# Head weights, context rows and the second attention's two matrices asked for later

## The edit

The head weights' transfer goes behind the last piece of the key weights. TensorE's eight products on them go behind the first projection, and VectorE's two operations behind the first value tile. The two matrices `wq1` and `wk1` are asked for behind the fifth staged piece (index 4) rather than behind the third. The groups of context rows move two pieces later.

```diff
+W1_BEHIND = NK
-ROW_TILES = {4: (0, 2), 5: (2, 4), 6: (4, 6), 7: (6, 8), 8: (8, SLOT_TILE), DOWN_PIECE: (SLOT_TILE, NF)}
+ROW_TILES = {6: (0, 2), 7: (2, 4), 8: (4, 6), 9: (6, 8), 10: (8, SLOT_TILE), DOWN_PIECE: (SLOT_TILE, NF)}
...
-            sp.dma_start(s.w_h[:, :, :], a["whT"]).then_inc(head_in, 16)
             for i, rows_of in enumerate(WK_PIECES):
                 sp.dma_start(w_raw[:, 0, rows_of, :], a["wkT"][:, rows_of, :]).then_inc(wk_in[i], 16)
                 for k in range(rows_of.start, rows_of.stop):
                     sp.dma_start(c_raw[:, 0, k, 0:CHUNKS[0][1]], a["ctxT"][:, k, 0:CHUNKS[0][1]]).then_inc(first_in[k], 16)
+            sp.dma_start(s.w_h[:, :, :], a["whT"]).then_inc(head_in, 16)
...
-                if k == 1:
-
-                    dve.wait_ge(head_in, 16)
-                    dve.wait_ge(head_turned, 1)
-                    s.link(dve, nc.vector.scalar_tensor_tensor(out=s.w_h[:, :, :], ...
-                    nc.vector.tensor_scalar(s.w_h[:, :, 16:24], s.w_h[:, :, 16:24], TAU, None, ALU.mult).then_inc(head_ready, 1)
...
                 take(use)
+                if use == ("V", 0, 0):
+                    dve.wait_ge(head_in, 16)
+                    dve.wait_ge(head_turned, 1)
+                    s.link(dve, nc.vector.scalar_tensor_tensor(out=s.w_h[:, :, :], ...
+                    nc.vector.tensor_scalar(s.w_h[:, :, 16:24], s.w_h[:, :, 16:24], TAU, None, ALU.mult).then_inc(head_ready, 1)
...
             s.keep_clock(pe, Y_BANK, WARM_START)
+            project_first()
             pe.wait_ge(eps_ready, 3)
             pe.wait_ge(head_in, 16)
             for k in range(NK):
                 mm = pe.matmul(ps[:, SUM_BANK, 0:24], head_ones, s.w_h[:, k, :], start=k == 0, stop=k == NK - 1)
             mm.then_inc(head_turned, 1)
-            project_first()
...
             for i in range(STAGE_SLOTS):
                 s.stage(sp, i)
-            sp.dma_start(wq1[:, :, :], a["wq1"]).then_inc(w1_in, 16)
-            sp.dma_start(wk1[:, :, :], a["wk1"]).then_inc(w1_in, 16)
...
                 sp.wait_ge(piece_lo, i - STAGE_SLOTS + 1)
                 s.stage(sp, i)
+                if i == W1_BEHIND:
+                    sp.dma_start(wq1[:, :, :], a["wq1"]).then_inc(w1_in, 16)
+                    sp.dma_start(wk1[:, :, :], a["wk1"]).then_inc(w1_in, 16)
```

More of the change, by code:

```diff
@@ L666, in vector @@
                                         ALU.subtract).then_inc(wk_lo_ready, 1)
-                if k == 1:
-                    dve.wait_ge(head_in, 16)
-                    dve.wait_ge(head_turned, 1)
-                    s.link(dve, nc.vector.scalar_tensor_tensor(out=s.w_h[:, :, :], in0=ps[:, SUM_BANK, 0:24].unsqueeze(1).to_broadcast([128, NK, 24]),
-                                                               scalar=-1.0 / D, in1=s.w_h[:, :, :], op0=ALU.mult, op1=ALU.add))
-                    nc.vector.tensor_scalar(s.w_h[:, :, 16:24], s.w_h[:, :, 16:24], TAU, None, ALU.mult).then_inc(head_ready, 1)
                 dve.wait_ge(first_hi_ready, k + 1)
@@ L734, in vector @@
                 take(use)
+                if use == ("V", 0, 0):
+                    dve.wait_ge(head_in, 16)
+                    dve.wait_ge(head_turned, 1)
+                    s.link(dve, nc.vector.scalar_tensor_tensor(out=s.w_h[:, :, :], in0=ps[:, SUM_BANK, 0:24].unsqueeze(1).to_broadcast([128, NK, 24]),
+                                                               scalar=-1.0 / D, in1=s.w_h[:, :, :], op0=ALU.mult, op1=ALU.add))
+                    nc.vector.tensor_scalar(s.w_h[:, :, 16:24], s.w_h[:, :, 16:24], TAU, None, ALU.mult).then_inc(head_ready, 1)
                 if use == ("K", 0, KG - 1):
```

## What the kernel has to compute

```python
x = x + tanh(g_xattn[0]) * L0_xattn(layernorm(x), ctx, Wq, Wk, Wv, Wo)   # 16 heads, 4 key heads, depth 96
x = x + tanh(g_ffn[0])   * L0_ffn(layernorm(x), ...)    # 4 streams of 128, mixed by a Sinkhorn matrix (50 double steps)
x = x + tanh(g_xattn[1]) * L1_xattn(layernorm(x), ctx, Wq, bq, Wk, bk)   # one head, depth 512
x = x + tanh(g_ffn[1])   * L1_ffn(layernorm(x), W_gate, W_up, W_down)    # 512 -> 1376 -> 512
```

## The kernel as it stood

| what | before |
|---|---|
| median of 3 runs | 277.15 us (276.55 to 278.39) |
| the profiled execution's own time | 275.88 us |
| its span, slowest core (core 2) | 274.1 us |
| spans of the 8 cores | 271.6 to 274.1 us |
| PE busy | 251.1 us (92%) |
| DVE busy | 166.9 us (61%) |
| ACT busy | 154.9 us (57%) |
| POOL busy | 126.7 us (46%) |
| chain that ended last, by engine | PE 59%, DMA 11%, ACT 10%, DVE 8%, POOL 7% |
| bytes moved on the hardware queue | 27.83 MB |

### Its profile

How to read it: one execution, slowest core, us unless ns; L and a number is a source line. 1 busy time by engine, 2 the same in 40 slices (tenths; PEclk the granted TensorE clock), 3 DMA queues, 4 the chain that set the end, 5 groups by cost and what they waited for, 6 DMA issues and landing times.

```text
span 274.1 us, 3846 instructions; the slowest of 8 cores (271.6 to 274.1 us)
## 1 busy us (share of the span) xinstructions
PE 251.1 (92%) x1322; PEld 211.8 (77%) x1322; DVE 166.9 (61%) x483; ACT 154.9 (57%) x315; POOL 126.7 (46%) x85
## 2 busy tenths in 40 slices
PE   7999999999999999999999938599399699999995
PEld 7999999997889888888896623499144587866795
DVE  2777335634779595794443578888888654474221
ACT  4577745263277775875988546435554535375120
POOL 8254583467038343643443033958369800066500
PEclk9999999999999999999999965555589999999999
DMA  6986331009400000000000059894694116700001
GB/s 155 276 283 218 115 98 32 0 0 289 172 0 2 0 0 0 5 0 2 0 1 1 2 140 296 280 348 177 219 290 160 48 41 183 231 0 2 0 0 30
DMA packets 9834, 28.06 MB, mean 102 GB/s; under 512 B 1448, under 2 KB 4080, under 8 KB 9432
## 3 DMA queue, kind: packets, MB, share of 16 engines
q1 hardware_dynamic: 9816, 27.83, 32.4%
HBM read 27.62 MB, written 0.20 MB: 102 GB/s over the span
## 4 chain that ended last, share of the span: by engine, by line
PE 59%; DMA 11%; ACT 10%; DVE 8%; POOL 7%; SPq 2%; issue 2%; ACTq 0%; DVEq 0%
PE ps L144 11%; PE ps L146 10%; PE ps L145 10%; DMA t_raw<-in_wgT 6%; PE ps L852 4%; DMA a_raw<-in_ctxT 3%; PE ps L907 3%; PE ps L904 3%; PE ps L905 3%; POOL t_halves L1195 2%; POOL t_gate_lo L1195 2%; POOL t_up_lo L1195 2%; DMA t_rows<-in_wgT 2%; PE ps L1631 1%; PE ps L1629 1%
## 5 line engine op out<-in xcount | busy, mean ns | idle before, releaser
L510 POOL TENSOR_TENSOR a_early<-a_p,a_early 128x400 fp32r<-128x400 f32 x29 | 33.5, 1155 | 47.8 <-ACT a_early L623 47.7
L708 DVE TENSOR_REDUCE a_maxima<-ps 100x1 f32<-100x384 f32 (+1 forms) x64 | 34.5, 556 | 10.3 <-PE ps L852 9.3
L1195 POOL TENSOR_TENSOR t_halves<-t_raw,t_halves 128x1024 fp32r<-128x1024 f32 (+2 forms) x9 | 22.8, 2551 | 33.1 <-ACT t_halves L1221 28.0
L632 ACT ACTIVATE a_p<-ps 128x400 f32<-128x400 f32 (+1 forms) x52 | 26.1, 501 | 14.5 <-PE ps L146 14.0
L623 ACT ACTIVATE a_early<-a_p 128x400 fp32r<-128x400 f32 (+1 forms) x52 | 27.5, 530 | 0.0
L852 PE MATMUL ps<-a_k_hi,a_q_hi 96*100 96x384 f32 (+1 forms) x64 | 22.3, 352 | 1.0 <-DVE a_maxima L708 0.8
L692 DVE TENSOR_TENSOR a_k_lo<-ps,a_k_hi 96x384 fp32r<-96x384 f32 (+3 forms) x24 | 13.4, 558 | 13.5 <-ACT a_k_hi L554 13.3
L489 POOL TENSOR_TENSOR a_wq_lo<-a_raw,a_wq_hi 128x1536 fp32r<-128x1536 f32 x4 | 14.0, 3506 | 15.4 <-ACT a_wq_hi L589 15.4
L729 DVE TENSOR_TENSOR a_early<-a_p,a_early 128x400 fp32r<-128x400 f32 (+1 forms) x23 | 13.2, 575 | 12.4 <-ACT a_early L623 12.2
L1502 PE MATMUL ps<-t_raw 128*128 128x512 f32 x32 | 16.4, 677 | 4.4 <-DVE t_factors_u L1335 4.4
L144 PE MATMUL ps<-a_wkv_hi,a_early 128*128 128x384 f32 (+2 forms) x58 | 20.2, 349 | 0.0
(11 more groups left out here) (313 smaller groups left out, 680.4 us busy)
## 6 DMA issues: line engine op xcount, KB each, us to landing
a_raw<-in_wqT SPq DMA_DIRECT2D x4, 768.0 KB, 7.0
a_raw<-in_woT SPq DMA_DIRECT2D x1, 3072.0 KB, 13.1
t_rows<-in_ctx SPq DMA_DIRECT2D x5, 512.0 KB, 6.8
t_raw<-in_ctxT SPq DMA_DIRECT2D x3, 722.0 KB, 7.8
t_raw<-in_wgT SPq DMA_DIRECT2D x3, 688.0 KB, 7.8
a_raw<-in_ctxT SPq DMA_DIRECT2D x8, 192.0 KB, 7.6
t_raw<-in_wdT SPq DMA_DIRECT2D x1, 1536.0 KB, 9.4
t_rows<-in_wuT SPq DMA_DIRECT2D x2, 688.0 KB, 6.0
```

The costliest lines, as they stand in the source:

```text
L510: nc.gpsimd.tensor_tensor(low, of, high.bitcast(F32), ALU.subtract).then_inc(p_lo_ready, 1)
L632: nc.scalar.activation(p[0:n, g % P_RING, :], ps[0:n, SCORE_BANKS[g % S_BANKS], 0:GT], ACT.Exp, scale=scale).then_inc(exp_done, 1)
L708: nc.vector.tensor_reduce(maxima[:, i * G + g, c:c + 1], ps[0:T, turn_bank(use), 0:CHUNKS[c][1]], AX.X, ALU.max).then_inc(rough_max, 1)
L1195: nc.gpsimd.tensor_tensor(low, of, high.bitcast(F32), ALU.subtract).then_inc(piece_lo, 1)
```

## Measured

The kernel now needs 1.5% more time.

The changed kernel took 282.86 us in the median of four runs (280.32 to 284.71), the kernel before 277.68 us (276.55 to 278.39) in the same set. The ratio is 1.0152 with a 95% interval of 1.0086 to 1.0217: slower by 1.5%. It leaves out the execution of 284.71 us, a slow one (over 1.5% above the fastest of the four). The profiled execution took 280.32 us, the least of the four, with a span of 278.5 us on its slowest core.

What follows compares the result with a forecast made beforehand. The prediction took the staging of pieces to set the end in the middle of the kernel. It summed +0.3 us at the start and -0.9 in the middle to 276.5 us after 277.15, range 274.9 to 278.6.

Steps and rivals of the forecast that it cites:

- The later head weights cost 0 to +0.5 us at the start: Start: first wait begins about 0.4 us earlier, eight small products behind the first projection cost about 0.9 us, partly absorbed.
- The matrices, asked for at about 176 us, should land near 185.5 us: Middle, staging queue: the two matrices, 2 MB, go behind the fifth piece and land near 185.5 us.
- The early pieces find a free queue: Middle, staging: early pieces no longer queue behind the matrices; the fifth took 8.35 us from issue to use before.
- From the landing the bias products take twice 6.96 us, the combining products 16.38 us: Middle, TensorE: 64 bias products end about 199.4 us, combining products about 215.8 against 212.7 before.
- ScalarE's copy and diagonals end 2.0 us behind the combining products, at 217.8 us, and 0.9 us of gain is kept: Middle, ScalarE: last copy and five diagonals end near 217.8 us, keeping about 0.9 of the possible 1.6 us.
- The pieces set the end, and the pair products can begin at most 1.6 us sooner: Middle: pair products waited for GpSimd until 217.47 us; the Sinkhorn chain's end at 214.93 limits the gain to about 1.6.
- GpSimd's waits become shorter: Middle, staging: GpSimd stood idle 4.68 us before one split; early pieces with a free queue were to relieve this.
- The strongest way to the other side: Matrices land at 188 us, mixing ends 1.2 us later, clock rises later: 279.0 us; slower by over 1% had chance 0.09.

Runs made afterwards that it cites:

- the two kernels that were to hold it: Kernel before with matrices moved alone, 8 of 64 bias products, extra TensorE products: ratio 1.0201; the same with GpSimd's three diagonals made by ScalarE: 1.0177.

## Review

### Why the prediction was wrong

The forecast was 276.5 us after 277.15, a small gain, and the kernel became 1.5% slower. The main cause of the measured loss is the late place of the second attention's two matrices in the queue. Asked for at 176 us rather than at 161, they let the first products on them begin at 184.8 to 189.3 us rather than at 174.8 to 178.8. TensorE has a fixed chain behind the landing: 13.8 us of bias products (the matrices times the biases), 15.4 to 17.0 of combining products (the matrices times each other), 2.0 of small products and 1.75 of pair products (those of the stream mixing, on the diagonals that GpSimd and ScalarE scale by the Sinkhorn result). Before, that chain had a wait of 4 to 11 us in it, for the 64th Sinkhorn half step, and its combining products ended 1.9 to 3.2 us ahead of the Sinkhorn result. The change used up that wait and more. The same two transfers also delayed the staged pieces behind them, and GpSimd's chain with them. Moved alone, the two transfers made the kernel 1.52% slower, as the whole change did. Put back, with all else of the change kept, they left 0.9991 of the time before. And when TensorE's chain alone was held to start at 187 to 191 us, with no transfer moved, the kernel lost 1.64%.

Point by point, as the prediction put it:

- *The later head weights cost 0 to +0.5 us at the start.* Right. The head weights' move alone measured 0.9999 (0.9978 to 1.0020). The eight products took 0.96 us behind the first projection, as the estimate of 0.9 said, and later waits absorbed them.
- *The matrices, asked for at about 176 us, should land near 185.5 us.* This is the first step that failed. On the slowest core they were in at 189.30 us. The prediction gives no rate. From the issue of the fifth piece (0.7 MB) at 176.1 us, it and the matrices behind it (2.1 MB) would need about 300 GB/s to be in at 185.5, by an estimate from their sizes. The windows of the slowest core show 235 GB/s from 176 to 182 us and 304 from 182 to 188. Cores 1, 3, 5 and 7 had the matrices at 184.8 to 185.8, as estimated, cores 0, 2, 4 and 6 at 188.3 to 189.3, and the time is that of the slowest core. From 176 to 182 us the first four moved 330 to 371 GB/s each and the other four 203 to 257. The Trainium skill, HBM Reference, section Specifications (TRN2), gives about 358 GB/s for each of two cores that stream at once; all eight streamed here, and the trace shows no such even share.
- *The early pieces find a free queue.* They did, and GpSimd's fifth split ended at 184.6 to 186.5 us rather than 186.1 to 189.5. But the windows of the slowest core show the price: from 170 to 176 us the queue moved 75 GB/s, against 300 before (core 2). The next piece may only be asked for when a slot is free, so no piece could fill that time. The matrices filled it in the kernel before. About 1.35 MB, (300 - 75) GB/s x 6 us, was not moved then and had to be moved behind the fifth piece.
- *From the landing the bias products take twice 6.96 us, the combining products 16.38 us.* Right to 0.5 us: 13.81 and 16.87 us.
- *ScalarE's copy and diagonals end 2.0 us behind the combining products, at 217.8 us, and 0.9 us of gain is kept.* This is the second step that failed. The 2.0 us are right (219.98 to 221.96), but the pair products do not end there. From the end of the combining products to the end of the pair products the chain takes 3.75 us (219.98 to 223.73): 0.43 and 1.56 us of small products stand between the combining products and the pair products, and the prediction left them out. The 1.56 us are products on the identity, which filled a wait before and now stand on the path. Even with a landing at 185.5 the end of the pair products would, by this estimate, have been 185.5 + 13.8 + 16.4 + 3.75 = 219.45 us, which is later than the 219.25 of before. The four cores whose matrices did land by 185.8 ended their pair products at 219.3 to 220.1 us. There was no gain to be had at that landing.
- *The pieces set the end, and the pair products can begin at most 1.6 us sooner.* This is a third step that failed. It was read from the slowest core, the only one whose pair products waited for GpSimd. In the other seven they waited for the Sinkhorn result, which the change does not touch, and the next slowest, 273.7 us against 274.1, was one of these. Pieces that were never late would, by this estimate, have given some 0.4 us in that execution.
- *GpSimd's waits become shorter.* Its idle time before, 4.68 us ahead of one split, did not go away, it moved: 6.54 us ahead of the sixth piece's split, since that piece now queues behind the matrices. GpSimd's twelfth split ended at 217.0 to 221.0 us, later than the 212.6 to 216.9 of before.
- *The strongest way to the other side: matrices in at 188 us, combining products' end past 218, a later rise of the clock at the start, 279.0 us.* The first two are what happened in cores 0, 2, 4 and 6. The start cost nothing, as the head weights' move alone shows. The size and the weight given to this case were too small.

The loss has a second support, which the slowest core of the changed kernel hides: in five of its eight cores the pair products also waited for GpSimd. With a quarter of the bias products TensorE's chain was 10 us shorter, its combining products ended at 212.2 to 213.4 us as before, and the mean end of the pair products came only from 221.2 to 220.5 us, because the pieces behind the matrices were late too. With the matrices behind the fourth piece they were in about 4 us sooner in the mean than behind the fifth, and the kernel was 2.07% slower, with the pieces' chain on top. So both chains are late by about as much. TensorE's late start alone makes the whole loss, the pieces' chain alone left 2.4 of the 3.1 us in the mean end of the pair products, and neither of the two tries at one of them paid.

What stays open: the profiled execution of the changed kernel is the fastest of its four, at 280.32 us. In a later one, of 283.48 us, core 4 showed a mean granted clock of 0.903 against 0.926. A fall of the clock behind the mixing, as seen with a quarter of the bias products (about 3 to 4 us longer) and in one core with the matrices put back (3.5 us), would make such a difference, but no trace of that execution exists, so this is argued and not shown. Nor is the share of the pieces' chain settled by itself: with a quarter of the bias products the clock fell, and the two kernels that were to hold it put 2.7 us of their own on the path.

### What to carry to other kernels

A transfer that is asked for early and used late may be what fills a queue that the slots of the next stage can't fill: before it is moved back, look for the stretch in which nothing else may be asked for (here 170 to 176 us). Add up the whole chain behind its landing on each engine, to the point where all chains meet, and take the landing from the rate that the slower cores get. See on all cores, not on the slowest alone, which chain sets the end before the change. Where two chains meet within a microsecond or two, shortening one shows the other, and the idle time made on TensorE can cost more by its clock (here about 3 to 4 us) than the shortening gives (0.7 us).

### What the runs showed of the hardware

In the slowest core of the changed kernel with a quarter of its bias products, two short waits of TensorE, of 2.61 and 1.88 us with other work between them, were followed by a granted clock of 0.50 from 222 to 230 us. The cost, about 3 to 4 us, is as much as the whole loss that was being studied, and in one execution it struck four cores (57.4 to 58.7 us from the end of the pair products to the end of the span) and spared the other four (54.4 to 54.6 us). It is not tied to late matrices: with them put back, one core of eight had 0.50 from 218 to 226 us and a rest of 58.0 us.

Eight cores that stream at once did not get the same rate: from 176 to 182 us, in the changed kernel, four moved 330 to 371 GB/s and four 203 to 257, and the same 2.1 MB were in up to 4.5 us apart.
